# Masked keys and normalised weights in three attention stages of a two-layer decoder, with sums on ScalarE and compares on GpSimd

## What was changed

In layer 0 and in the cross attention, the selection matrices, the products with them and ScalarE's copies go. GpSimd multiplies the keys, high and low, with a mask that has four copies of each key row, one for each head of a group; the scores of a group are then products of 32 rows by 512 columns, for two groups in turn. In both self attentions the exponentials are summed and GpSimd multiplies them with the reciprocal before they are transposed, so the division at the end and the transposes that it needed go, and the product with the values writes the transposed result. In layer 0 all sums are VectorE's; in layer 1 ScalarE accumulates those of groups 0 and 2. The self attention of layer 1 splits queries and keys into high and low half-precision parts, made by ScalarE and VectorE, and its scores are three half-precision products; GpSimd adds the two shift rows of its layer norms to the residual. In the cross attention the negation of the row maximum moves from VectorE to GpSimd, and the compare of group 3 too. The periods of the timetables go from 14.5, 16 and 19 to 17, 18 and 22, with other task lengths. The functions that are only removed are in the code above.

```diff
...
+            def spread(s, i, n):
+                if n == 0:
+                    pool.wait_ge(t.high.sem[s], t.high.at(i, 0))
+                else:
+                    pool.wait_ge(t.low.sem[s], t.low.at(i))
+                k, masked = ((kh, khm), (kl, klm))[n]
+                pool.tensor_tensor(masked[:, s, :, :], k[:, s, :].unsqueeze(1).to_broadcast([P, HG, P]),
+                                   owner[:, :].unsqueeze(2).to_broadcast([P, HG, P]), ALU.mult
+                                   ).then_inc(t.masked.sem[s], 1)
+
+            def scale(s, i, g):
+                pool.wait_ge(t.rcp.sem[s], t.rcp.at(i, g))
+                e = eh[:, s, g * HG * P:(g + 1) * HG * P].rearrange("p (h k) -> p h k", h=HG)
+                pool.tensor_tensor(e, e, rcp[:, s, g * HG:(g + 1) * HG].unsqueeze(2).to_broadcast([P, HG, P]),
+                                   ALU.mult).then_inc(t.p.sem[s], 1)
...
+            def total_and_reciprocal(s, i, g):
+                dve.wait_ge(t.eh.sem[s], t.eh.at(i, g))
+                heads = slice(g * HG, (g + 1) * HG)
+                steps.mark(dve.tensor_reduce(total[:, s, heads],
+                                             eh[:, s, g * HG * P:(g + 1) * HG * P].rearrange("p (h k) -> p h k", h=HG),
+                                             AX_X, ALU.add))
                 steps.after()
-                dve.tensor_tensor(ao[:, s, :].rearrange("p (h d) -> p h d", h=H), o[:, :, 0:DH],
-                                  rcp[:, s, :].unsqueeze(2).to_broadcast([P, H, DH]),
-                                  ALU.mult).then_inc(t.ao.sem[s], 1)
+                dve.reciprocal(rcp[:, s, heads], total[:, s, heads]).then_inc(t.rcp.sem[s], 1)
...
-            def spread(s, i):
-
-                pe.wait_ge(t.low.sem[s], t.low.at(i))
-                for hi, lo, b in ((("qh", qh), ("ql", ql), 1), (("kh", kh), ("kl", kl), 0)):
-                    for j in range(HG):
-                        out = bank[s][b][:, j * P:(j + 1) * P]
-                        for n, (part, x) in enumerate((hi, lo)):
-                            m = pe.matmul(out, pick[part][:, j, :, :, :].rearrange("p g c d -> p (g c d)"), x[:, s, :],
-                                          start=n == 0, stop=n == 1)
-                    m.then_inc(t.spread_ps.sem[s], 1)
...
+            def scores(s, i, pair):
+                if pair == 0:
+                    pe.wait_ge(t.masked.sem[s], t.masked.at(i, 1))
+                else:
+                    pe.wait_ge(t.eh.sem[s], t.eh.at(i, 1))
+                pe.sem_inc(tgate, 1)
+                for b in range(2):
+                    g = 2 * pair + b
+                    for part in range(2):
+                        pe.matmul(bank[s][b][:, :], flip16[:, :], bias[:, part, g * 512:(g + 1) * 512],
+                                  start=part == 0, stop=False, skip_group_check=True)
+                for n, (q, k) in enumerate(((qh, khm), (qh, klm), (ql, khm))):
+                    for b in range(2):
+                        g = 2 * pair + b
+                        r = slice(32 * g, 32 * g + 32)
+                        m = pe.matmul(bank[s][b][:, :], q[r, s, :], k[r, s, :, :].rearrange("p h k -> p (h k)"),
+                                      start=False, stop=n == 2, skip_group_check=True, tile_position=(32 * g, 0))
+                        if n == 2:
+                            m.then_inc(t.sh_ps.sem[s], 1)
...
+            def weigh(s, i):
+                pe.wait_ge(t.pt.sem[s], t.pt.at(i, NG - 1))
                 for j in range(HG):
-                    h = g * HG + j
-                    m = pe.matmul(bank[s][1][j * VW:(j + 1) * VW, g * P:(g + 1) * P], va[:, s, h, :],
-                                  pt[:, s, h * P:(h + 1) * P], start=True, stop=True, tile_position=(0, j * VW))
-                if g == NG - 1:
-                    m.then_inc(t.o_ps.sem[s], 1)
-
-            def turn_heads(s, i):
-                pe.wait_ge(t.o.sem[s], t.o.at(i))
-                for g in range(NG):
-                    m = pe.transpose(bank[s][0][:, g * P:(g + 1) * P], ot[:, s, g * P:(g + 1) * P], ident[:, :])
-                m.then_inc(t.ot_ps.sem[s], 1)
-
-            def turn_out(s, i):
-                pe.wait_ge(t.ao.sem[s], t.ao.at(i))
-                pe.transpose(bank[s][0][:, 0:P], ao[:, s, :], ident[:, :]).then_inc(t.aot_ps.sem[s], 1)
+                    for g in range(NG):
+                        h = g * HG + j
+                        m = pe.matmul(bank[s][1][g * VW:(g + 1) * VW, 0:P], va[:, s, g, j * VW:(j + 1) * VW],
+                                      pt[:, s, h * P:(h + 1) * P], start=j == 0, stop=j == HG - 1,
+                                      skip_group_check=True, tile_position=(0, g * VW))
+                m.then_inc(t.aot_ps.sem[s], 1)
...
+    SUMMED = (0, 2)
...
+            def queries_low(s, i):
+                dve.wait_ge(t.qh.sem[s], t.qh.at(i))
+                for b in range(2):
+                    part = slice(HC // 2 * b, HC // 2 * (b + 1))
+                    m = dve.tensor_tensor(qtl[:, s, part, :], bank[s][1 - b][:, :].rearrange("p (c t) -> p c t", t=P),
+                                          qth[:, s, part, :], ALU.subtract)
+                m.then_inc(t.ql.sem[s], 1)
...
+            def total_and_reciprocal(s, i, g):
+                dve.wait_ge(t.e.sem[s], t.e.at(i, g))
+                heads = slice(g * HG, (g + 1) * HG)
+                if g not in SUMMED:
+                    steps.mark(dve.tensor_reduce(total[:, s, heads],
+                                                 ex[:, s, g * HG * P:(g + 1) * HG * P].rearrange("p (h k) -> p h k", h=HG),
+                                                 AX_X, ALU.add))
+                    steps.after()
+                dve.reciprocal(rcp[:, s, heads], total[:, s, heads]).then_inc(t.rcp.sem[s], 1)
...
-                                       ACT.Exp, bias=nmx[:, s, h:h + 1])
+                                       ACT.Exp, bias=nmx[:, s, h:h + 1],
+                                       accum_out=total[:, s, h:h + 1] if g in SUMMED else None)
...
+                for b in range(2):
+                    pe.matmul(bank[s][b][:, :], identb[:, :], mask[:, :, :].rearrange("p h k -> p (h k)"),
+                              start=True, stop=False, skip_group_check=True)
                 for j in range(HG):
-                    m = pe.matmul(out[:, j * P:(j + 1) * P], qt[r, s, HG * (g % 2) + j, :], kt[r, s, :],
-                                  start=False, stop=True, skip_group_check=True, tile_position=(D * (g // 2), 0))
-                m.then_inc(t.s_ps.sem[s], 1)
+                    for n, (q, k) in enumerate(((qth, kth), (qth, ktl), (qtl, kth))):
+                        for b in range(2):
+                            r = slice(D * b, D * b + D)
+                            m = pe.matmul(bank[s][b][:, j * P:(j + 1) * P], q[r, s, HG * pair + j, :], k[r, s, :],
+                                          start=False, stop=n == 2, skip_group_check=True, tile_position=(D * b, 0))
+                            if j == HG - 1 and n == 2:
+                                m.then_inc(t.s_ps.sem[s], 1)
...
-            def weigh(s, i, g):
-
-                if g < 2:
-                    pe.wait_ge(t.pt.sem[s], t.pt.at(i, NG - 2 + g))
-                else:
-                    pe.wait_ge(t.ao.sem[s], t.ao.at(i, g - 2))
-                for j in range(HG):
-                    h = g * HG + j
-                    m = pe.matmul(bank[s][g % 2][:, j * (D + 1):(j + 1) * (D + 1)],
-                                  pt[:, s, h * P:(h + 1) * P], va[:, s, :], start=True, stop=True)
-                m.then_inc(t.o_ps.sem[s], 1)
-
-            def turn_out(s, i):
-                pe.wait_ge(t.ao.sem[s], t.ao.at(i, NG - 1))
-                for c in range(HC):
-                    m = pe.transpose(bank[s][c // 4][:, c % 4 * P:(c % 4 + 1) * P], ao[:, s, c * P:(c + 1) * P],
-                                     ident[:, :])
+            def weigh(s, i, pair):
+
+                pe.wait_ge(t.pt.sem[s], t.pt.at(i, pair + 2))
+                for b in range(2):
+                    g = 2 * pair + b
+                    m = pe.matmul(bank[s][pair][D * b:D * b + D, :], va[:, s, :], pt[:, s, g * 512:(g + 1) * 512],
+                                  start=True, stop=True, tile_position=(0, D * b))
                 m.then_inc(t.aot_ps.sem[s], 1)
...
+    ON_POOL = (3,)
...
+            def negate(s, i, g):
+
+                pool.wait_ge(t.top8.sem[s], t.top8.at(i, g))
+                pool.tensor_tensor(nmx[:, s, g * HG:(g + 1) * HG], top[:, s, g * HG:(g + 1) * HG, 0],
+                                   minus[:, :].to_broadcast([P, HG]), ALU.mult).then_inc(t.nmx.sem[s], 1)
+
+            def above(s, i, g):
+
+                pool.wait_ge(t.next8.sem[s], t.next8.at(i, g))
+                pool.wait_ge(t.kept.sem[s], t.kept.at(i, g - 1))
+                pool.sem_inc(pgate, 1)
```

(115 more changed lines are left out.)

402 lines of the change are left out of this document (159 added, 243 removed).

## The computation

```python
x = x + L0_attn(layernorm(x))             # 16 heads of 8, relative position bias, softmax over keys
x = x + L0_xattn(layernorm(x), ctx)       # one head of 1024, softmax over queries
x = x + L0_ffn(layernorm(x))              # 8 experts, the best 2 of each token, then layer norm
x = x + L1_attn(layernorm(x))             # 16 query heads of 64 on one key and value head, causal
x = x + L1_xattn(layernorm(x), ctx)       # 16 heads of 8; only the 12 largest scores of a row are kept
x = x + L1_ffn(layernorm(x))              # 64 experts, the best 4 of each token

# L1_attn
sim  = einsum('bhid,bjd->bhij', q, k)     # masked above the diagonal
attn = softmax(sim)
out  = layernorm(einsum('bhij,bjd->bhid', attn, v) merged @ w_out)
# L1_xattn
threshold = top_k(rel, 12)[0][..., -1:]
attn = softmax(where(rel < threshold, -inf, rel))
```

## Baseline

| what | value |
| --- | --- |
| time, median of 3 | 2622.08 us |
| profiled execution: its own time, its span | 2621.88 us, 2620.1 us |
| granted TensorE clock, mean of the span | 0.822 |
| PE busy | 1994.3 us (76%) |
| DVE busy | 1654.3 us (63%) |
| ACT busy | 1443.4 us (55%) |
| POOL busy | 575.7 us (22%) |
| L1662 ACT exponentials, cross attention | 163.5 us, 391 ns each |
| L1297 ACT exponentials, self attention of layer 1 | 145.9 us, 368 ns each |
| L429 DVE row maxima, layer 0 | 88.5 us, 691 ns each |
| L1523 POOL masking of 128x512, cross attention | 148.7 us, 1162 ns each |
| L1355 PE scores, self attention of layer 1 | 151.6 us, 289 ns each |

### One profiled run, no edit

How to read it: one execution, slowest core, us unless ns; L and a number is a source line. 1 busy time by engine, 2 the same in 40 slices (tenths; PEclk the granted TensorE clock), 3 DMA queues, 4 the chain that set the end, 5 groups by cost and what they waited for, 6 DMA issues and landing times. The chain is left out here.

```text
span 2620.1 us, 53062 instructions
## 1 busy us (share of the span) xinstructions
PE 1994.3 (76%) x17102; PEld 1519.9 (58%) x17103; DVE 1654.3 (63%) x5862; ACT 1443.4 (55%) x3660; POOL 575.7 (22%) x670
## 2 busy tenths in 40 slices
PE   4898889678999969999999946676776754377630
PEld 3565556465676758888888834454554442265520
DVE  1444444444777755666666649999999977355652
ACT  1777777416998964555555526666666642333310
POOL 1000000001101001111111112222222226753446
PEclk8999999857999988999999966656666655688875
DMA  4000000060000000000000000000000002554432
GB/s 92 6 5 5 4 5 5 1 257 25 18 10 18 2 25 1 1 0 0 0 0 0 0 12 5 4 5 4 5 5 4 2 20 88 161 185 154 149 119 60
DMA packets 92361, 95.52 MB, mean 36 GB/s; under 512 B 24338, under 2 KB 68546, under 8 KB 90178
## 3 DMA queue, kind: packets, MB, share of 16 engines
q1 hardware_dynamic: 84034, 77.09, 9.4%
q0 software_dynamic: 8192, 16.79, 2.0%
HBM read 49.79 MB, written 44.06 MB: 36 GB/s over the span
## 5 line engine op out<-in xcount | busy, mean ns | idle before, releaser
L950 DVE TENSOR_TENSOR f_hidden_low<-f_hidden,f_hidden_high 128x512 f16<-128x512 f32 x256 | 185.7, 731 | 106.3 <-ACT f_hidden_high L1067 105.5
L1297 ACT ACTIVATE s_ex<-s_bank,s_nmx 128x128 f32<-128x128 f32 x512 | 145.9, 368 | 160.9 <-DVE s_nmx L1252 160.9
L1523 POOL TENSOR_TENSOR c_sc<-c_over,c_ex 128x512 f32<-128x512 bf16 x128 | 148.7, 1162 | 376.6 <-DVE c_over L1601 319.0
L1662 ACT ACTIVATE c_ex<-c_sc,c_nmx 128x128 f32<-128x128 f32 x512 | 163.5, 391 | 66.0 <-POOL c_sc L1523 44.5
L1063 ACT ACTIVATE f_hidden<-f_up,f_b 128x512 f32<-128x512 f32 x256 | 174.7, 683 | 20.2 <-PE f_up L1020 20.1
L429 DVE TENSOR_REDUCE nmx<-bank 128x4 f32<-128x512 f32 x128 | 88.5, 691 | 154.2 <-PE bank L601 154.0
L1191 POOL TENSOR_TENSOR s_rstd<-s_mom,s_neghalf 128x1 f32<-128x1 f32 x128 | 70.2, 549 | 490.4 <-DVE s_mom L179 490.4
L498 ACT ACTIVATE eh<-bank,nmx 128x128 f32<-128x128 f32 x512 | 147.2, 381 | 55.3 <-DVE nmx L429 55.3
L1032 PE MATMUL f_down<-f_w_high,f_hidden_high 128*128 128x128 f16 x1024 | 174.8, 219 | 1.2 <-DVE f_hidden_low L950 1.2
L1032 PE MATMUL f_down<-f_w_low,f_hidden_high 128*128 128x128 f16 x1024 | 174.8, 219 | 0.0
L1032 PE MATMUL f_down<-f_w_high,f_hidden_low 128*128 128x128 f16 x1024 | 174.8, 219 | 0.0
(11 more groups left out here) (375 smaller groups left out, 5725.1 us busy)
## 6 DMA issues: line engine op xcount, KB each, us to landing
slots_in<-r_zeros SPq DMA_DIRECT2D x16, 1024.0 KB
e_xg<-slots_in SPq DMA_DIRECT2D x64, 256.0 KB, 2.9
slots_out<-e_yo SPq DMA_DIRECT2D x64, 256.0 KB
f_w<-in_L_ffn_W SPq DMA_DIRECT2D x16, 256.0 KB, 3.0
e_staged<-in_L_ffn_keys SPq DMA_DIRECT2D x16, 256.0 KB, 3.7
e_staged<-in_L_ffn_values SPq DMA_DIRECT2D x16, 256.0 KB, 3.9
xres<-in_x SPq DMA_DIRECT2D x4, 512.0 KB, 6.2
cx<-in_ctx SPq DMA_DIRECT2D x32, 64.0 KB, 1.8
```

The source lines that it names most:

```text
L950: eng.tensor_tensor(hidden_parts[1][:, n % RING, c, :], hidden[:, n % RING, c, :], hidden_parts[0][:, n % RING, c, :], ALU.subtract).then_ ...
L1297: m = act.activation(ex[:, s, h * P:(h + 1) * P], bank[s][g % 2][:, h % HG * P:(h % HG + 1) * P], ACT.Exp, bias=nmx[:, s, h:h + 1])
L1523: pool.tensor_tensor(sc[:, s, g * 512:(g + 1) * 512].rearrange("p (h k) -> p h k", h=HG), over[:, s, :, :], ex[:, s, :].rearrange("p (h k) ...
L1662: m = act.activation(ex[:, s, h % HG * P:(h % HG + 1) * P], sc[:, s, h * P:(h + 1) * P], ACT.Exp, bias=nmx[:, s, h:h + 1])
```

## Measured

The kernel now needs 6.5% more time.

The changed kernel took 2791.8 us, the median of three runs (2790.53 to 2799.32): 1.065 times the kernel before, with a 95% interval from 1.0615 to 1.0677. It is slower by 170 us. The span of the profiled execution grew from 2620.1 to 2790.0 us, the mean granted clock of TensorE fell from 0.822 to 0.741.

What follows compares the result with a forecast made beforehand. TensorE was taken to bound layer 1's self attention (99% busy) and layer 0 (90%), VectorE the cross attention (93%). Savings of 75, 35 and 50 us, 160 off 2622, gave 2462 us, range 2385 to 2570.

Steps and rivals of the forecast that it cites:

- What leaves TensorE leaves the time: Self attention of layer 1: TensorE, 99% busy at full clock, sets the time, so work taken off it shortens the stage.
- 75 us in the self attention of layer 1: Turning goes and weighing falls from 4.0 to an estimated 2.6 us: 2.4 us saved a sequence, 75 us in 32.
- 35 us in layer 0: Spreading products and five transposes go, larger scores take much back: 1.1 us a sequence, 35 us in all.
- fit beside TensorE but lengthen each chain: Layer 0: VectorE's sums (4 x 0.7 us) and GpSimd's scaling (4 x 1.16 us) run beside TensorE, lengthening each chain.
- 50 us off for VectorE's lighter load: Cross attention, layer 1: VectorE loses negation and one of four compares, 2.66 of 18.2 us; 60% counted as real, 50 us.
- The rival named in the prediction: TensorE, waiting on GpSimd's scaling, gets the cross attention's clock in all three stages: about 2700 us; slower given 0.07.

## Looking back

### Why the prediction was wrong

**The main cause.** The kernel became slower because its engines were given longer fixed orders: the timetables' periods went from 14.5, 16 and 19 to 17, 18 and 22, with other task lengths. The changed kernel's own instructions, in the orders of other timetables (periods 14.5, 17.25 and 16.5, the last with the old lengths of some tasks), took 2516 us where they had taken 2792: 276 us. The kernel before, given nothing but the three long periods, went from 2625 to 2854 us. Both differences point the same way, and each is larger than the loss of 170 us that had to be explained. GpSimd's new work had its part under the long orders only: with its big operations cut to one column, which leaves out the normalisation and the masked keys, the changed kernel took 2612 us with the long orders, and 2507 with the others. So it is the long orders, together with GpSimd's longer operations in them, that made this kernel slower than the one before.

**"What leaves TensorE leaves the time."** The prediction put the saved work straight into the time, 75 us in the self attention of layer 1 and 35 us in layer 0. With the other orders these stages took 435 us (before: 513) and 401 us (before: 438), which is 78 and 37 us less. That the numbers come so near is partly luck. With those orders TensorE was no longer full (83% and 84% busy), and its busy time a sequence fell by 4.5 us in the self attention (99% of 16.0 us before, 83% of 13.6 then), where the prediction took 2.4 us off; with another order, and all sums on VectorE, the same stage took 468 us. In the changed kernel as it stands the saved work bought nothing, since the stages took 520 and 533 us.

**The step that failed** is the one from work to time. The prediction said that VectorE's sums and GpSimd's scaling "fit beside TensorE but lengthen each chain", took 1.1 us a sequence off layer 0 without working that figure out, and let the fullest engine go on setting the pace. The diff shows the new periods, and the sum had no term for them. After the change none of these engines was full: TensorE was busy for 82% in layer 0 and 77% in the self attention, VectorE for 73% in the cross attention. In place of a full engine the order and its waits set the pace, by the 276 and the 229 us above. One such wait can be read in layer 0: GpSimd started the second mask of the keys 2.1 us after these keys were there, behind other work, and TensorE waited 18 of 300 us for the masks. With the other orders it started 0.8 us after them, and TensorE waited for none. That wait is 1 us a sequence of the 3 us by which layer 0 became slower.

**The cross attention.** The prediction took 50 us off for VectorE's lighter load. The stage took 660 us, 83 more than before, and with the other orders 593, still 16 more. Of the moved work, the negation alone gave 28 us in those orders: with it back on VectorE the stage took 621 us. The moved compare explains little of the loss: with all compares on VectorE and a timetable to match, the stage took 645 us, 14 less than the changed kernel's. GpSimd's time for the masks does not hold the stage either: with the masking cut to one column it took 590 us in the other orders.
**The rival named in the prediction** was that TensorE would wait for GpSimd's scaling, get the clock of the cross attention in all three stages, and end at about 2700 us. The direction was right, the mechanism was not. (By its own paces, 18 and 15.5 us a sequence where the kernel before took 16.4 and 13.6 by its rows, it would have ended near 2730 us.) The clock fell less (0.77 in layer 0 and 0.91 in the self attention), and it did not set the long pace: in three stretches of layer 0 at clocks of 0.88, 0.77 and 0.79 ScalarE finished the same 180 instructions, and with a period of 15.25 layer 0 was 48 us shorter at a clock of 0.76. It has a share in the fastest order only: at 0.76 TensorE was busy 13.0 us a sequence, and with the other orders, at 0.97, a sequence took 12.5 us in all. GpSimd's time was on the path, but only through the order. With its scaling and masking cut to one column the kernel took 2612 us under the long orders and 2507 us under the others, where the full work took 2792 and 2516 us. So the same GpSimd work costs about 180 us in one order and 9 in the other, where the runs with the full work spread over 6 us.

**What is not shown** is which loop of waits closes in each stage, and so where most of the added time arises. The orders differ at many places at once, and a period is no plain dial: in layer 0 the steps from 17 to 15.25 and to 14.5 gave 48 and 132 us, in the self attention 0.75 less gave 85 us, and the old instructions of layer 0 lost only 19 us at a period of 17, with TensorE still 89% busy.

### What to carry to other kernels

When a change also rewrites the fixed order of the engines, price the order as a term of its own, and time the old instructions with the new order and the new instructions with another one before the work itself is judged. Idle time ahead of a task says for whom the engine waits; whether that holds up other work is read from how long after its inputs each task starts (here 2.1 us in one order and 0.8 in the other), since a short busy time says nothing about that. And when no engine is full after a change that was to relieve the fullest, the next question is what paces the stage, not what else could be moved.

### What the runs showed of the hardware

An operation of VectorE can take longer beside one of GpSimd. The centring of a row block (one tensor_scalar of 128x128) in the self attention, by tile, first in the kernel before, then after, then the changed kernel with GpSimd's big operations on one column:

```profile
L1224 DVE TENSOR_SCALAR s_xn<-xres,s_mom,s_rstd x32: 336/337/345, 981.6 to 1483.7; 128x128 f32 x28, 128x128 f32<-128x128 f32 x4
```

```profile
L1221 DVE TENSOR_SCALAR s_xn<-xres,s_mom,s_rstd x32: 338/940/942, 1074.6 to 1583.5; 128x128 f32 x28, 128x128 f32<-128x128 f32 x4
```

```profile
L1222 DVE TENSOR_SCALAR s_xn<-xres,s_mom,s_rstd x32: 336/346/348, 1013.4 to 1461.6; 128x128 f32 x28, 128x128 f32<-128x128 f32 x4
```

The same instruction takes 337 ns, then 940, then 346: the 0.6 us more come and go with GpSimd's operations of 1039 ns. One of 0.94 us, for instance, starts at 1254.32 us, within a scaling of 1.04 us from 1254.13. With the other orders, in which the stage is 85 us shorter, the median is 940 ns as well, so this is not what the orders differ by. The old negation on VectorE shows it too. Its mean of 0.49 us, at which the prediction took it, hides a median of 170 ns and a longest of 1158; one of 1.15 us starts at 1704.11 us, just behind the start of a GpSimd masking of 1.16 us at 1704.07:

```profile
L1583 DVE TENSOR_SCALAR c_nmx<-c_top x128: 156/170/1158, 1554.0 to 2129.5; 128x4 f32<-128x4 f32 x128
```

The Trainium skill, "SBUF — State Buffer", section "SBUF: two separate sides", says that VectorE in some of its modes and GpSimd lock a shared port pair for a whole instruction, and that "the other fully blocks". The trace agrees as far as it goes: the added 0.6 us of the centring, and the 1.0 us of the longest negation, stay below one GpSimd operation.

Two prices can be read as well. A compare of 128x128 on GpSimd takes 602 ns, so the four of a group take 2.4 us where VectorE's one of 128x512 takes 0.69. And each exponential that ScalarE sums brings a reading of the accumulator of 212 ns, as the kernel after shows in 1200 to 1500 us:

```profile
L1294 ACT ACTIVATION_READ_ACCUMULATOR s_ex<-s_bank,s_nmx 128x1 f32 x147 | 31.2, 212 | 0.0
```
